# Value products with the values stationary, probabilities normalised ahead of them, and a new order on all engines

## The edit

The value product takes the placed values (64 keys by 64 channels) as the stationary operand and moves the transposed probabilities of 32 queries, so its result has the channels in its partitions and the tokens in its columns. It goes directly, by one ScalarE copy, into the operand of the Wo product; the transposes of the output are gone. The odd pairs of heads land with their two heads swapped, so Wo is loaded by four transfers that place its rows accordingly. The probabilities are multiplied by the reciprocal of their sum on VectorE ahead of their own transposes. The stage lists of all engines have a new order.

```diff
         def load_wo(sp, l):
-            sp.dma_start(Wo6[:, :, :], a["Wo"][ds(l, 1), :, :, :].rearrange("o p c n -> (o p) c n")).then_inc(s_wo, 16)
+            for odd in range(2):
+                for hd in range(2):
+                    to = swapped(hd, odd)
+                    sp.dma_start(Wo6[to, odd::2, :], a["Wo"][ds(l, 1), DH * hd:DH * (hd + 1), odd::2, :]
+                                 .rearrange("o p c n -> (o p) c n")).then_inc(s_wo, 16)
...
-        BY, BOT, BQT, BO, BKT, BPT = BQ, BK, BV, BV, BS, BS
+        BY, BQT, BO, BKT, BPT = BQ, BV, BV, BS, BS
...
+        def swapped(hd, pair):
+            half = hd if pair % 2 == 0 else 1 - hd
+            return slice(DH * half, DH * (half + 1))
...
-        def oT_pe(pe, i, n, newer):
-            pe.wait_ge(t_on, n + 2)
-            if newer:
-                pe.wait_ge(t_nk, n + 3 + 2)
-            eight_transposes(pe, BOT, lambda j: On[:, j * P:(j + 1) * P]).then_inc(t_oT, 1)
...
         def pT_pe(pe, i, n, newer):
-            pe.wait_ge(t_exp, n + 2)
+            pe.wait_ge(t_pn, n + 2)
...
-            for p in range(PAIRS):
+            for p2 in range(PAIRS // 2):
                 for w in range(NWIN):
-                    for hd in range(2):
+                    for p, hd in ((2 * p2, 0), (2 * p2, 1), (2 * p2 + 1, 0), (2 * p2 + 1, 1)):
                         r = slice(KEYS * hd, KEYS * (hd + 1))
-                        mm = pe.matmul(PS[WIN * w:WIN * (w + 1), BO + hd, p * DH:(p + 1) * DH],
-                                       pT[r, p, WIN * w:WIN * (w + 1)], Vp[r, w, p, :], start=True, stop=True)
+                        mm = pe.matmul(PS[swapped(hd, p), BO + p % 2, p // 2 * P + WIN * w:p // 2 * P + WIN * (w + 1)],
+                                       Vp[r, w, p, :], pT[r, p, WIN * w:WIN * (w + 1)], start=True, stop=True)
...
         def oTc_act(act, i, n):
-            act.wait_ge(t_oT, n + 2)
+            act.wait_ge(t_o, n + 2)
             act.wait_ge(t_y, n - 1 + 2)
-            act.activation(OTs[:, :, :].rearrange("p c t -> p (c t)"), two_banks(BOT), ACT.Copy).then_inc(t_oTc, 1)
+            act.activation(OTs[:, :, :].rearrange("p c t -> p (c t)"), two_banks(BO), ACT.Copy).then_inc(t_oTc, 1)
...
-        def onorm_dve(dve, i, n):
+        def pnorm_dve(dve, i, n):
...
+            p = heads(ssub[:, :], KEYS)
+            dve.tensor_tensor(p, p, orec[:, :].unsqueeze(2).broadcast_to([P, HEADS, KEYS]), ALU.mult).then_inc(t_pn, 1)
...
-        def mean_block_pe(pe, j, k, transposed):
+        def mean_block_pe(pe, j, k):
...
-            if transposed:
-                pe.wait_ge(t_oTc, k - 3 + 2)
+            pe.wait_ge(t_nk, k + 2)
+            pe.wait_ge(t_xs, 2 * j + 1 + 2)
```

More of the change, by code:

```diff
@@ L198, in build @@
         orec = sb("orec", [P, HEADS], scope=work)
-        On = sb("On", [P, INNER], scope=work)
         OTs = sb("OTs", [P, PAIRS, P], scope=work)
@@ L949, in layer, with k_pe @@
             return value if isinstance(i, int) else eng.snap(value)
-        def k_pe(pe, i, half, older, normed, multiplied):
+        def k_pe(pe, i, half, normed, multiplied):
             n = i
@@ L954, in k_pe @@
             pe.wait_ge(t_xt, n + 2)
-            if older:
-                pe.wait_ge(t_oTc, n - 4 + 2)
-            if normed is not None:
+            pe.wait_ge(t_nk, n - 1 + 2)
+            if normed is not None and block_on(normed):
                 pe.wait_ge(f_ln, normed + 2)
-            if multiplied is not None:
+            if multiplied is not None and block_on(multiplied):
                 pe.wait_ge(f_hg2, multiplied + 2)
@@ L967, in q_pe @@
                 pe.wait_ge(t_h, n - 4 + 2)
-            if added is not None:
+            if added is not None and block_on(added):
                 pe.wait_ge(f_h, added + 2)
-            if multiplied is not None:
+            if multiplied is not None and block_on(multiplied):
                 pe.wait_ge(f_hg, multiplied + 2)
@@ L1045, in wo_pe @@
                 pe.wait_ge(t_nq, n + 3 + 2)
+            else:
+                pe.wait_ge(t_h, n - 1 + 2)
             for c in range(PAIRS):
-                mm = pe.matmul(PS[:, BY, 0:P], Wo6[:, c, :], OTs[:, c, :], start=(c == 0), stop=(c == PAIRS - 1))
+                mm = pe.matmul(PS[:, BY, 0:P], Wo6[:, c, :], OTs[:, c % 2 * 4 + c // 2, :], start=(c == 0), stop=(c == PAIRS - 1))
             mm.then_inc(t_y, 1)
@@ L1170, in rope_dve, with red_dve @@
             wait_apart(dve, t_rope, l + 2)
-        def red_dve(dve, i, n):
+        def red_dve(dve, i, n, k):
             dve.wait_ge(t_sm, n + 1)
-            for k, squares in enumerate((t_sqq, t_sqk)):
-                dve.wait_ge(squares, n + 2)
-                dve.tensor_reduce(ss[:, k, :], heads(sqk[:, k, :], DH), AX.X, ALU.add).then_inc(t_red, 1)
+            dve.wait_ge((t_sqq, t_sqk)[k], n + 2)
+            dve.tensor_reduce(ss[:, k, :], heads(sqk[:, k, :], DH), AX.X, ALU.add).then_inc(t_red, 1)
         def rotate_dve(dve, i, n, k):
@@ L1259, in shift_copies, with xs_pool @@
             wait_apart(pool, done, n + 2)
-        def xs_pool(pool, i, n, newer):
+        def xs_pool(pool, i, n):
             off = column(pool, i, HALO)
-            if newer:
-                wait_apart(pool, t_rotq, n + 3 + 2)
             wait_apart(pool, t_h, n + 2)
@@ L1293, in var_block_pe, with gate_block_pe @@
             pe.matmul(VAR, onesm[:, :], fsq[:, :], start=True, stop=True).then_inc(f_var, 1)
-        def gate_block_pe(pe, j, k, transposed):
+        def gate_block_pe(pe, j, k):
             pe.wait_ge(s_w1, layer(pe, j, FPL, 16 * UP_LOADS))
             pe.wait_ge(f_fx, j + 2)
-            if transposed:
-                pe.wait_ge(t_oTc, k - 3 + 2)
+            pe.wait_ge(t_nk, k + 2)
             for c, (c0, m) in enumerate(CH):
@@ L1303, in gate_block_pe, with up_block_pe @@
             pe.matmul(UP[2], W1[:, c0:c0 + m], fx[:, :], start=True, stop=True).then_inc(f_g, 1)
-        def up_block_pe(pe, j, k, rotated):
+        def up_block_pe(pe, j, k):
             pe.wait_ge(f_h, j - 1 + 2)
-            if rotated:
-                pe.wait_ge(t_nq, k + 2)
+            pe.wait_ge(t_nq, k + 2)
             for c, (c0, m) in enumerate(CH[0:2]):
@@ L1311, in up_block_pe, with down_block_pe @@
             mm.then_inc(f_a, 1)
-        def down_block_pe(pe, j, k, rotated):
+        def down_block_pe(pe, j, k):
             pe.wait_ge(s_w2, layer(pe, j, FPL, 16 * DOWN_LOADS))
             pe.wait_ge(f_hg, j + 2)
-            if rotated:
-                pe.wait_ge(t_nq, k + 2)
+            pe.wait_ge(t_nq, k + 2)
             for c, (c0, m) in enumerate(CH):
@@ L1381, in shift_block_pool, with tile_on, block_on @@
             shift_copies(pool, XSA, off, h, f_xa, j)
[L1383 to L1390, removed]
+        LEAD = 5
+        def tile_on(k):
+            return not isinstance(k, int) or 0 <= k < TILES
+        def block_on(j):
+            return not isinstance(j, int) or 0 <= j < BLOCKS
@@ L1392, in macros, with last_tile @@
+        def last_tile(k):
+            return min(k, TILES - 1) if isinstance(k, int) else k
         def macros(eng, body):
             for m in range(LEAD):
-                body(eng, m, *active(m))
+                body(eng, m)
             with eng.Fori(LEAD, BLOCKS) as m:
[L1397 to L1464, removed]
-                    sq_block_act(act, m - 3)
-                    rsqrt_block_act(act, m - 3)
-                if on[0]:
-                    root_act(act, k, k, a)
-                if c == 0 and blocks[4]:
-                    gelu_block_act(act, m - 4)
@@ L1472, in layers_dve @@
-        def layers_dve(dve, m, tiles, blocks):
-            for c in range(2):
-                k, on = 2 * m + c, tiles[c]
-                if on[2]:
-                    sub_dve(dve, k - 2, k - 2)
-                if on[3]:
-                    rec_dve(dve, k - 3, k - 3)
-                if c == 0 and blocks[5]:
-                    add_block_dve(dve, m - 5)
-                if c == 0 and on[4]:
-                    resid_dve(dve, k - 4, k - 4)
-                if on[3]:
-                    onorm_dve(dve, k - 3, k - 3)
-                if c == 1 and blocks[4]:
-                    mul_block_dve(dve, m - 4)
-                if c == 1 and on[4]:
-                    resid_dve(dve, k - 4, k - 4)
-                if on[0]:
-                    rotate_dve(dve, k, k, 1)
-                if on[2]:
-                    sum_dve(dve, k - 2, k - 2)
-                if on[0]:
-                    rotate_dve(dve, k, k, 0)
-                if c == 1 and blocks[3]:
-                    centre_block_dve(dve, m - 3)
-                if on[0]:
-                    red_dve(dve, k, k)
-                if on[1]:
-                    max_dve(dve, k - 1, k - 1)
@@ L1502, in layers_pool @@
-        def layers_pool(pool, m, tiles, blocks):
-            for c in range(2):
-                k, on, a, b = 2 * m + c, tiles[c], c, 1 - c
-                if on[0]:
```

(206 more changed lines are left out.)

17 lines of the change are left out of this document (6 added, 11 removed).

## The program it belongs to

```python
def attn_layer(x, Wqkv, qs, ksc, Wo):
    q, k, v = split(x @ Wqkv)                 # 128 -> 3 x 1024, 16 heads of 64
    q, k = rotary(l2norm(q) * qs), rotary(l2norm(k) * ksc)
    sim = where(mask, -max, einsum('bhwie,bhwje->bhwij', bq, bk2) * QK_SCALE)
    attn = softmax(sim, -1)                   # 32 queries x 64 keys in a window
    out = einsum('bhwij,bhwje->bhwie', attn, bv2)
    return out.reshape(b, n, 1024) @ Wo
def ffn_layer(x, g, bln, W1, b1, W2, b2):
    a, gate = split(layernorm(x) * g + bln) @ W1 + b1)
    return a * gelu(gate) @ W2 + b2
for i in range(6):
    x = attn_layer(shift_tokens(x), ...) + x
    x = ffn_layer(shift_tokens(x), ...) + x
```

## Baseline

| | before |
|---|---|
| median of three runs | 4408.6 us (4404.42 to 4410.96) |
| profiled execution, its own time | 4410.09 us |
| span in the profile | 4408.3 us |
| TensorE busy (PE) | 3993.1 us, 91% of the span |
| VectorE, ScalarE, GpSimd busy | 3099.2, 2605.9, 2016.0 us |
| busy in the stretch 2500 to 3000 us: PE, VectorE, ScalarE, GpSimd | 483.63, 384.68, 339.19, 302.84 us |
| granted TensorE clock in that stretch | 1.00 |

### Its profile

One profiled execution on the slowest core, in us unless ns is written; L12 is line 12 of the kernel. 1 busy time (PEld: TensorE's weight loads), 2 busy tenths in 40 slices (PEclk: granted clock), 3 DMA queues, 4 the chain that ended last, 5 costly groups with the idle time before them and its releaser, 6 DMA issues.

```text
span 4408.3 us, 167738 instructions
## 1 busy us (share of the span) xinstructions
PE 3993.1 (91%) x68056; PEld 2791.3 (63%) x68248; DVE 3099.2 (70%) x4050; ACT 2605.9 (59%) x3841; POOL 2016.0 (46%) x2046
## 2 busy tenths in 40 slices
PE   6887677776899999999999999999999999999998
PEld 4662223553667777777777776777767777677776
DVE  4761333785777777777777777777777777777775
ACT  3223344433566666666666666666666666666665
POOL 0000000004556665666656665666666665666653
PEclk9998899998999999999999999999999999999998
DMA  2000111000222223222232223222232222322222
GB/s 89 0 0 0 39 57 58 0 0 24 69 58 60 64 72 76 57 66 58 72 76 59 65 58 80 68 65 59 63 80 63 65 57 67 77 69 60 62 61 58
DMA packets 144600, 246.17 MB, mean 56 GB/s; under 512 B 36064, under 2 KB 38880, under 8 KB 143136
## 3 DMA queue, kind: packets, MB, share of 16 engines
q1 hardware_dynamic: 144544, 245.41, 21.5%
HBM read 41.72 MB, written 2.23 MB: 10 GB/s over the span
## 4 chain that ended last, share of the span: by engine, by line
PE 77%; ACT 9%; issue 7%; DVE 5%; POOL 1%; DMA 1%; SPq 0%; DVEq 0%; ACTq 0%; POOLq 0%; PEldq 0%
PE PS L943 19%; PE PS L981 12%; PE PS L1047 8%; PE PS L1037 6%; PE PS L1022 6%; PE PS L1301 3%; PE PS L1319 3%; PE PS L1310 2%; ACT sqk L1063 2%; ACT OTs L1085 2%; ACT pT L1080 2%; PE PS L466 2%; PE PS L1015 2%; PE PS L1289 1%; PE PS L488 1%
## 5 line engine op out<-in xcount | busy, mean ns | idle before, releaser
L1187 DVE TENSOR_TENSOR m<-PS,ropel 128x1024 f32<-128x1024 f32 x768 | 904.7, 1220 | 529.5 <-ACT sqk L1058 386.8
L943 PE MATMUL PS<-Wqkv,xt 128*128 128x512 f32 x2304 | 1091.7, 596 | 33.3 <-DVE wmask L1739 22.4
L1248 POOL TENSOR_TENSOR m<-m,rqk 128x1024 f32<-128x1024 f32 x384 | 731.4, 1925 | 259.7 <-ACT rqk L1103 259.7
L1241 POOL TENSOR_TENSOR m<-m 128x512 f32<-128x512 f32 x384 | 489.0, 1273 | 789.2 <-DVE m L1187 789.2
L943 PEld LDWEIGHTS PS<-Wqkv,xt 128*128 128x128 f32 x2304 | 395.6, 192 | 314.4 <-issue 291.1
L981 PEld LDWEIGHTS PS<-ident,m 128*128 128x128 f32 x3072 | 360.3, 141 | 211.8 <-issue 210.7
L1242 POOL TENSOR_TENSOR m<-m 128x512 f32<-128x512 f32 x384 | 488.6, 1272 | 0.0
L1177 DVE TENSOR_REDUCE ss<-sqk 128x16 f32<-128x1024 f32 x384 | 448.7, 1210 | 0.0
L981 PE MATMUL PS<-ident,m 128*128 128x128 f32 x3072 | 399.1, 273 | 7.1 <-DVE ssub L1198 6.1
L1047 PEld LDWEIGHTS PS<-OTs,Wo 128*128 128x128 f32 x3072 | 375.0, 193 | 14.5 <-issue 4.0
L1047 PE MATMUL PS<-OTs,Wo 128*128 128x128 f32 x3072 | 377.1, 276 | 1.3 <-issue 1.3
(11 more groups left out here) (219 smaller groups left out, 6848.0 us busy)
## 6 DMA issues: line engine op xcount, KB each, us to landing
Vp<-vst SPq DMA_DIRECT2D x1152, 128.0 KB, 2.4
Vp<-vst SPq DMA_DIRECT2D x768, 64.0 KB, 2.0
weight<-spread SPq DMA_DIRECT2D x8, 2048.0 KB, 7.0
Wqkv<-in_Wqkv SPq DMA_DIRECT2D x18, 512.0 KB, 5.3
Wo<-in_Wo SPq DMA_DIRECT2D x6, 512.0 KB, 4.8
X<-in_xT SPq DMA_DIRECT2D x1, 2048.0 KB, 8.8
out_xT<-X SPq DMA_DIRECT2D x8, 256.0 KB, 2.8
W<-in_W SPq DMA_DIRECT2D x6, 341.0 KB, 2.7
```

What stands on the lines that cost most here:

```text
L943: mm = pe.matmul(PS[:, bank + j, :], x, Wqkv[:, c0:c0 + GW], start=True, stop=True)
L1187: ins = dve.tensor_tensor(heads(product[:, k, :], DH), heads(two_banks((BQ, BK)[k]), DH), table, ALU.mult)
L1241: pool.tensor_tensor(r[:, :, 0:mid], r[:, :, 0:mid], w[:, :, mid:DH], ALU.add)
L1248: pool.tensor_tensor(r, r, rqk[:, half, k * HEADS:(k + 1) * HEADS].unsqueeze(2).broadcast_to([P, HEADS, DH]), ALU.mult).then_inc((t_rotq, ...
```

## On the chip

Change in run time: -4.1%.

The changed kernel takes 4224.62 us (median of four, 4221.61 to 4230.67) against 4409.18 us for the kernel before in the same comparison (median of four): a ratio of 0.9585, 95% interval 0.9568 to 0.9601, 184.6 us less. Its profiled execution took 4225.55 us with a span of 4223.8 us. The forecast was 4250 us.

The account below looks back on a forecast made before the run. TensorE was taken to bound the six attention and feed-forward layers: 4408.6 - 167 (transposes) - 80 (wait) + 84 (wider loads) = 4246 us, put at 4250 us as some wait stays; range 4150 to 4400 us.

Parts of the forecast that it names:

- Transposes: TensorE, attention and feed-forward layers: removing the eight output transposes, 0.87 us a set, saves 167 us over 192 tiles.
- The wait before the mean product: TensorE idles 80.4 us there, 78.3 us for ScalarE's copy of the transposed output; nearly all was expected back.
- The value products: Loading 64 columns instead of 32 makes a tile's 128 loads take 1.86 us instead of 1.42, adding 84 us.
- The reason given for 14.5 ns: A 64-column load holds its array quadrant for 58 ns; four quadrants loading at once give one load every 14.5 ns.
- 4 us allowed for waits: Some wait was expected to stay, so the sum of 4246 us was put at 4250 us.
- The strongest way to the other side: Value products already paced by loaded columns double to 2.84 us; 273 us added outweigh 247 saved: 4435 us; slower given 0.11.
- Room on the other engines: VectorE, ScalarE and GpSimd were said to have 115 us and more to spare of 500 us.
- The longer chain from scores to the transposes of the probabilities: VectorE's normalisation lengthens this chain, but nearly ten us of TensorE work now stand between scores and transposes.

## Looking back

### Why the prediction was right in its time, and where its terms were off

The main cause is that TensorE's own work per pass bounds the loop, and the change made it shorter and took the waiting out of it: 34.10 us a pass became 32.23, and 96 passes times 1.87 us are 180 of the 184.6 us measured. Four terms make the 1.87 us.

**Transposes, forecast -167 us: right.** Two sets of eight at 0.87 us are 1.74 us a pass. With a set of transposes made twice in each tile of the changed kernel, nothing else changed, the time rose by 158 us and the pass by 1.75 us.

**The wait before the mean product, forecast -80 us: right in size, incomplete in its reason.** The prediction put it down to the copy of the transposed output, which the removal takes away together with the new order. 1.7 us are left of 80.4. Yet it was a matter of order: with all transposes kept and only the mean and the variance product moved behind their neighbours, the kernel before took 4343.1 us, 67 us less. And removing the transposes alone exchanges it for another wait: the new products in the old order took 4364.2 us, only 46 us less than before, because the projection of the values then waits for ScalarE's 1.03 us copy of the transposed q, which the removed transposes had helped to cover, by about 0.33 us in each half pass. With the new products in place, the new order of all engines is thus worth the difference between 4364.2 and 4224.6 us, 140 us: it is what turns the removed work into time. The new order with the old products was not run. In the sum this term was a little too small: 80 us are the waiting in 89 of the passes, and 0.90 us in all 96 are 86.

**The value products, forecast +84 us: this step failed, mis-sized.** The tile's products grew from 1.42 us to 2.07 and 2.00, +0.62 us on average, 119 us in 192 tiles. With the operands alone put back (the output in the wrong layout, the run good for its time only) they were 1.41 and 1.48 us again. The fault lies in what was compared: a bare pace (128 loads at 14.5 ns, 1.86 us) was held against a stretch of the chain, 1.42 us, that holds more than the pace. The group's busy time before, 287.5 us in 192 tiles or 1.50 us each, less the 0.226 us of one product, over 127 steps, is 10.0 ns a step, 1.28 us of the 1.42. By the same sum the pace after is 14.7 ns, so the pace was met, and its growth of 4.7 ns times 128 is 0.60 us.

The reason given for 14.5 ns, four quadrants of the array of which each is held 58 ns by its load, fits the trace: in the changed kernel the loads start in fours, and a four follows the last one after 58 ns (median). With eight products in a row on only two quadrants they start in twos, again 55 to 59 ns apart; the loads of the next eight products come in between before the first eight are through, so the mean went to 18 ns and not to 29, and the products took 2.45 us. It made no difference whether the two quadrants shared their rows. What stays open is what makes up the 58 ns: that it is the loaded columns alone is not shown, for with 32 columns loaded and 64 moved, in the kernel before, eight loads take 67 ns (median), where 0.9 ns a column would hold each of eight parts of the array for only 29 ns. The Trainium skill's page "TensorE: Matmul & The Clock Gate" (LDWEIGHTS) lets the load go with the columns, at 1.2 columns a nanosecond. The growth of the single loads' durations agrees roughly: 105, 135 and 194 ns for 32, 64 and 128 columns, about 0.9 ns a column, though each is some 80 ns longer than its columns alone give by that rate. The pace of packed loads followed the columns only in part, 10.0 to 14.7 ns for twice as many.

**Not forecast: -45 us from what stands ahead of a product.** The gate's first products take 1.50 us behind the scores and 1.29 behind a projection, the mean product 0.69 behind the wait and 0.43 behind a projection; together 0.47 us a pass. The kernel before with the variance product moved shows it a third time: its down products, behind the variance product in place of the value products, took 1.30 in place of 1.50 us. The Trainium skill's page "TensorEngine Tiling (Array Packing)" (Key Properties) says that a change of the tiling mode drains TensorE. These 0.2 us behind the packed products agree; the mean product's case is one of a wait and not of a mode. The trace leaves a second reading that no run separates from it: behind the scores the gate's first weight load, 0.19 us long, starts only 0.07 us before the scores end, behind a projection 0.60 us before the projection ends, so it may be this load that stands bare.

The missed 45 us cover the 35 us by which the products were set too low: two errors that cancel, and so some luck in the total. With 6 us more from the wait, 4 us allowed for waits that did not come and 5 us of gain that the account of the pass does not hold, the time came out 25 us under the forecast, inside its range of 4150 to 4400 us. The strongest way to the other side, products doubled to 2.84 us, did not come: 64 columns for 32 cost 1.44 times, not twice.

**Room on the other engines: right, but less than it looked.** The longer chain from scores to the transposes of the probabilities stopped TensorE hardly anywhere; 3.4 us of waiting are named for it from 1400 to 4200 us. When the products' operands were put back and they took 1.18 us a pass less, 0.30 us came back, in part as a wait for GpSimd's scaling of q, though GpSimd is busy in only 333 of 500 us there.

### What to carry to other kernels

Where TensorE is nearly full, write down its list for one pass with durations from the chain and change the terms there; sum up over the passes only at the end, and compare a stretch with a stretch, not with a bare pace. A stage that is removed had also covered the copies of other stages: look for what needs its time before counting it as a gain, and give the list a new order with it. Swapping the operands of small products trades moved columns for loaded columns, and in packed products the loaded ones are not free.

### What the runs showed of the hardware that was not expected

Products of 64x64 quadrants took a load every 14.7 ns with four quadrants in turn and every 18 ns with two, whether these lay in the same half of the rows (2.45 us a tile) or in different halves (2.45 us). Both go back to one repeat: loads start in fours with four quadrants in turn and in twos with two, 58 ns from one group to the next, and the twos of the next eight products start before those of the last eight have ended. A full-array product behind packed products took 0.2 us more than behind another full-array product: 1.50 against 1.29 us for the gate, 1.50 against 1.30 for the down product. The granted clock was 1.00, the upper of its two levels (2.4 GHz), in all the stretches compared here but in the new products in the old order, where it was 0.99: from 1400 to 4200 us it fell there three times to 0.5 (1.2 GHz) for 6.8 us, each time just after TensorE had stood still for 2.1 us.
